# Rounding the heads on ScalarE instead of GpSimd in the heads loop of a conv and mixture-of-experts block

## The chip, the core and the metric

One core of a Trainium2 chip. The metric is the device time of one execution in microseconds, the median of several runs.

## The reference

Two blocks over an image tensor x (32 images, 256 channels, 14x14), all in fp32. Each block has a convolution-like part and a token part, with residual additions:

```python
x = x + L0_conv(ln_c(x))          # three lookup-table convolutions with batch norms
t = tokens(x); t = t + L0_ffn(ln_t(t))    # 32 experts, top 2
x = x + L1_conv(ln_c(x))          # squeeze and excite, 8 gated experts
# L1_ffn: heads of 32 channels, 16 experts of 128 hidden units, top 2
h = ln_t(t) @ Wm + bm
tk = h.reshape(-1, 32)
w = softmax(tk @ expert_emb)
hmid = gelu(einsum('td,edi->tei', tk, W1) + b1)
eo = einsum('tei,eio->teo', hmid, W2) + b2
out = (selected(eo, top2(w)) * top2_weights).sum(1).reshape(...) @ Wo + bo
```

The change lies where `h` is made: it is needed as a sum of two parts in the short matmul format (float32r), the rounded value and the rest.

## The kernel before

The kernel is a row of stages, each a block in which every engine has its own instruction stream and semaphores order them; a stage begins when all engines have ended the one before. The **heads loop** (lines 1729 to 2121) takes the outputs of the first expert layer to the heads of the second. It works on T = 16 chunks of two images (CH = 392 tokens; two channel halves on 128 partitions, so a full tile is 128x784). It is a software pipeline: in step `s` of VectorE, ScalarE and TensorE (s from 1 to 23) each part works on a chunk a fixed number of steps back: `weigh_first` and `weigh_second` (expert outputs times routing weights) on chunk s-1, the first norm (`deviation_1`, `square_1`, `inverse_1`) on s-2, `normalise_1` and the gate's exponent on s-3, `sigmoid_exp` and `excite` on s-4, the second norm on s-5, `normalise_2`, `linear` (h = v @ Wm) and `heads` on s-6, `choose` and `weights_exp` (softmax of the router) on s-7. The order within a step is the order of the calls, written out by hand. On VectorE `choose` stands ahead of `gate_share`, which waits for `gate_exp` of ScalarE, and `excite` and `add_experts` end the step; steps 13 to 20 have pieces of the top-2 routing (L1627 to L1650) at their end.

GpSimd has its own count: in turn c it issues eight indirect gathers for chunk c (`gather`, L1780) and then splits chunk c-8 (`split`, LEAD = 8). A gather of chunk c needs both weighings of chunk c-3 (GB = 3 buffers), the second of which is `weigh_second` in step c-2.

`heads` (ScalarE, L1956) evicts the product of `linear` into `hs`, which has two buffers; so it waits for `lo` of the chunk two back. `split` (GpSimd) makes from it `hs_r[:, 0]`, the rounded value (L1787, semaphore `hi`), and `hs_r[:, 1]`, the rest (L1789, semaphore `lo`). `hs_r` has one buffer. SyncE waits for `lo`, stores both parts to `hs_d` (L1747, semaphore `f_hst`, 32 for each chunk), then waits for `weights_exp` and stores its result. The next stage, which runs the 16 experts, loads `hs_d` first.

Of the kernel before, what the change touches and what calls it, by code (L numbers as in the profile page):

```python
# [24 lines left out]
ACT = mybir.ActivationFunctionType  # L25
# [19 lines left out]
def wait(eng, sem, value):  # L45

    if not (isinstance(value, int) and value <= 0):
        eng.wait_ge(sem, value)
# [33 lines left out]
def build(nc, x, c1T, c2T, c3T, invts, lut1, lut2, lut3, bn1, bn2, bn3, routerT, w_moe,  # L82
          se_w1T, se_b1, se_w2T, se_b2, se_wgT, se_bg, wm, bm, emb, w1, b1, w2, b2, wo, bo, out):
    with ExitStack() as ctx:
# [3 lines left out]
        def sem(name):  # L88
            return nc.alloc_semaphore(name=name)
# [807 lines left out]
        with phase() as c2:  # L897
# [17 lines left out]
            def live(c):  # L915
                return 0 <= c < T

            with nc.Block() as block:
                @block.gpsimd
                def _(eng):  # L920
                    eng.memset(nm[:], 0.0).then_inc(S["one"], 1)
                    eng.wait_ge(S["one"], 1)
                    eng.memset(nm[:].rearrange("p s (q x) -> p (s q) x", x=32)[:, :, 16:18], 1.0).then_inc(S["one"], 1)
                    for t in range(T):
                        wait(eng, S["y"], t + 1)

                        wait(eng, S["nsc"], (t - 1) * 2)
                        eng.tensor_copy(y_r[:, t % 2], y[:, t % 3]).then_inc(S["yr"], 1)
# [747 lines left out]
        def route_store(eng, r, use):  # L1676
            wait(eng, Q["got"], use + 1)
            for c, at_, off, n in GATE_STORES[r]:
                eng.dma_start(wt_d.ap()[c].rearrange("h e n -> (h e) n")[:, at_:at_ + n], wts[:, off:off + n]).then_inc(q_wst, 16)

        H = {k: sem(f"h_{k}") for k in ("w", "set", "scl", "w0", "y", "tr", "x2", "mean1", "dev1", "sq1", "var1", "log1", "rstd1", "n1",
                                        "ys", "gate", "max", "gexp", "hid", "div", "gtr", "gt", "bc", "mul", "w2", "sgx", "sig", "x3",
                                        "mean2", "dev2", "sq2", "var2", "log2", "rstd2", "n2", "lin", "hs", "hi", "lo", "lgd", "mx", "dl", "exp")}
        GB = 3
        h_g = [sem(f"h_g{b}") for b in range(GB)]
        f_hst = sem("f_hst")
# [27 lines left out]
        hs = BIG[:, 2 * T * CH:2 * T * CH + 4 * CH].rearrange("p (u h c) -> p u h c", u=2, h=2)  # L1714
        hs_r = xs.bitcast(F32R)
# [13 lines left out]
        with nc.Block() as block:  # L1729
# [33 lines left out]
            @block.gpsimd  # L1763
            def _(eng):
                eng.memset(embd[:], 0.0).then_inc(H["set"], 1)
                eng.iota(rev_i[:], pattern=[[-1, NE]], base=NE, channel_multiplier=0).then_inc(Q["set"], 1)
                eng.wait_ge(Q["set"], 1)
                eng.tensor_copy(rev16[:], rev_i[:]).then_inc(Q["set"], 1)
                eng.memset(foldm[:], 0.0).then_inc(Q["set"], 1)
                for r in range(4):  # L1770
                    eng.wait_ge(Q["set"], r + 3)

                    eng.affine_select(out=foldm[:], in_=foldm[:], compare_op=ALU.not_equal, fill=1.0,
                                      base=-32 * r, pattern=[[-1, HD]], channel_multiplier=1).then_inc(Q["set"], 1)
                def gather(c):
                    wait(eng, H["w0"], c - GB + 1)
                    wait(eng, H["y"], 2 * (c - GB + 1))
                    for s in range(NSUB):
                        for j in range(2):
                            eng.indirect_dma_start(gath[:, c % GB, 2 * s + j], None, yg_d.ap(),  # L1780
                                                   bass.IndirectOffsetOnAxis(ap=SLOT[:, c * NSUB + s, j:j + 1], axis=0)).then_inc(h_g[c % GB], 16)

                def split(c):
                    wait(eng, H["hs"], c + 1)

                    wait(eng, f_hst, c * 32)
                    eng.tensor_copy(hs_r[:, 0], hs[:, c % 2]).then_inc(H["hi"], 1)  # L1787
                    wait(eng, H["hi"], c + 1)
                    eng.tensor_tensor(hs_r[:, 1], hs[:, c % 2], hs_r[:, 0].bitcast(F32), ALU.subtract).then_inc(H["lo"], 1)  # L1789

                LEAD = 8
                for c in range(T + LEAD):
                    if live(c):
                        gather(c)
                    if live(c - LEAD):
                        split(c - LEAD)
# [115 lines left out]
            @block.scalar  # L1912
            def _(eng):
                def weigh_first(c):
                    wait(eng, h_g[c % GB], (c // GB + 1) * 16 * NSUB * 2)

                    wait(eng, H["tr"], c - 1)
                    for s in range(NSUB):
                        m = eng.activation(yn[:, c % 2, s], gath[:, c % GB, 2 * s], ACT.Copy, scale=P12[:, c * NSUB + s, 0:1])
                    m.then_inc(H["w0"], 1)  # L1920

                def square_1(c):
                    wait(eng, H["dev1"], c + 1)

                    wait(eng, H["var1"], c)
                    eng.activation(sq[:], OUT[:, :, c], ACT.Square).then_inc(H["sq1"], 1)

                def square_2(c):
                    wait(eng, H["dev2"], c + 1)

                    wait(eng, H["var2"], c)
                    eng.activation(sq2[:], vv[:, c % 2], ACT.Square).then_inc(H["sq2"], 1)

                def inverse_1(c):
                    wait(eng, H["var1"], c + 1)

                    wait(eng, H["n1"], c)
                    eng.activation(rs[:], psM[:, 0:CH], ACT.Ln, bias=eps_c[:, 0:1]).then_inc(H["log1"], 1)
                    wait(eng, H["log1"], c + 1)
                    eng.activation(rs[:], rs[:], ACT.Exp, scale=-0.5).then_inc(H["rstd1"], 1)  # L1940

                def inverse_2(c):
                    wait(eng, H["var2"], c + 1)

                    wait(eng, H["n2"], c)
                    eng.activation(rs2, psO[:, 0:CH], ACT.Ln, bias=eps_t[:, 0:1]).then_inc(H["log2"], 1)
                    wait(eng, H["log2"], c + 1)
                    eng.activation(rs2, rs2, ACT.Exp, scale=-0.5).then_inc(H["rstd2"], 1)

                def heads(c):  # L1950
                    wait(eng, H["lin"], c + 1)

                    wait(eng, H["lo"], c - 1)
                    wait(eng, H["lgd"], c - 1)
                    for m_ in range(2):
                        m = eng.activation(hs[:, c % 2, m_], ps4[:, m_, 0:CH], ACT.Identity, bias=bm_s[:, m_:m_ + 1])  # L1956
                    m.then_inc(H["hs"], 1)

                def gate_exp(c):
                    wait(eng, H["max"], c + 1)  # L1960
                    eng.activation(gate[:, 0], gate_ps, ACT.Exp, bias=gs[:, 0:1], accum_out=gs[:, 1:2]).then_inc(H["gexp"], 1)
                    eng.activation(hid[:], hid_ps, ACT.Relu, bias=b1t[:, 0:1]).then_inc(H["hid"], 1)

                def gate_turned(c):
                    wait(eng, H["gtr"], c + 1)
                    eng.activation(gT[:], gt_ps, ACT.Copy).then_inc(H["gt"], 1)

                def sigmoid_exp(c):
                    wait(eng, H["w2"], c + 1)

                    wait(eng, H["sig"], 2 * c)
                    eng.activation(sg[:], sg_ps.rearrange("p (h b) -> p h b", h=2), ACT.Exp, scale=-1.0).then_inc(H["sgx"], 1)

                def weights_exp(c):
                    wait(eng, H["dl"], c + 1)

                    wait(eng, f_wst[c % 2], c // 2 * 16)
                    eng.activation(exf[:, c % 2], dlf[:], ACT.Exp).then_inc(H["exp"], 1)

                eng.wait_ge(H["w"], 16 * 12)  # L1980
                for s in range(1, T + 8):
                    if live(s - 1):
                        weigh_first(s - 1)
                    if live(s - 2):
                        square_1(s - 2)
                    if live(s - 6):
                        heads(s - 6)
                    if live(s - 5):
                        square_2(s - 5)
                    if live(s - 2):  # L1990
                        inverse_1(s - 2)
                    if live(s - 4):
                        sigmoid_exp(s - 4)
                    if live(s - 3):
                        gate_exp(s - 3)
                    if live(s - 3):
                        gate_turned(s - 3)
                    if live(s - 5):
                        inverse_2(s - 5)
                    if live(s - 7):  # L2000
                        weights_exp(s - 7)
# [508 lines left out]
```

## Time and profile before

| | |
|---|---|
| median of 3 runs | 2269.23 us (2260.85 to 2269.43) |
| the profiled execution's own time | 2266.82 us |
| its span, first to last instruction | 2265.1 us |
| heads loop within the span | 1119 to 1412 us |
| busy in the whole span | TensorE 88%, VectorE 59%, ScalarE 56%, GpSimd 41% |
| mean granted TensorE clock | 0.918 |

Starts are microseconds from the first instruction of the span. PE is TensorE, PEld its weight loads, DVE VectorE, ACT ScalarE, POOL GpSimd. L1787 is line 1787 of the kernel before. A granted clock of 1.00 is 2.4 GHz, of 0.50 1.2 GHz. In the rows, tiles stand under the name of the storage they lie in: `hs` in BIG, `hs_r` and the normalised values in xv, the second inverse in `at`. A row that ends in x4 is four instructions in one, with their time from first start to last end; a wait of an engine stands as the idle time before an instruction, with its releaser.

### The profile page before, as it was taken

The page shows a single profiled execution, that of the slowest core. Times are in us where ns is not written, and L with a number is a line of the kernel's source. Part 1 is how long each engine was busy: PE and PEld are TensorE (multiplying, and loading weights), DVE is VectorE, ACT ScalarE, POOL GpSimd, SP SyncE. Part 2 cuts the span into 40 slices and gives each one's busy share as a digit, 9 for nine tenths or more (in the row PEclk, how much of TensorE's full clock was granted, in tenths as well). Part 3 has the DMA queues.
Part 4 walks back from the last instruction along what each step waited for, and adds up shares of the span by engine and source line. Part 5 has one row for each costly group of instructions (what it writes and reads, how often), then busy time and mean ns, then how long its engine had stood idle before and what let it go on. Part 6 is the DMA issues. An engine that isn't in the chain of part 4 may idle for free. (4 is left out here: it accounts for less than half of the span.)

```text
span 2265.1 us, 35460 instructions
## 1 busy us (share of the span) xinstructions
PE 1992.9 (88%) x12482; PEld 1142.5 (50%) x12483; DVE 1326.1 (59%) x2071; ACT 1278.2 (56%) x1634; POOL 933.9 (41%) x700
## 2 busy tenths in 40 slices
PE   6999789999797786388569986999999999999998
PEld 3444455555454565377446654444444444444444
DVE  5666434555455877122258895567676767666643
ACT  2444222222254433022135542999999999999997
POOL 4333111211000577300178841455555555555554
PEclk7999859999899766699869998999999999999999
DMA  2110031221352443377623433898889899999995
GB/s 58 30 30 15 10 107 60 73 66 40 125 182 83 120 137 112 100 209 204 183 73 100 136 104 105 213 231 232 228 227 234 232 233 232 238 231 228 231 238 129
DMA packets 313681, 329.44 MB, mean 145 GB/s; under 512 B 48678, under 2 KB 288886, under 8 KB 313398
## 3 DMA queue, kind: packets, MB, share of 16 engines
q1 hardware_dynamic: 279542, 281.74, 46.9%
q0 software_dynamic: 12288, 25.72, 3.8%
q10 hardware_dynamic: 21696, 19.93, 2.6%
q8 instruction: 95, 1.56, 0.3%
q14 instruction: 60, 0.49, 0.1%
HBM read 227.87 MB, written 99.37 MB: 144 GB/s over the span
## 5 line engine op out<-in xcount | busy, mean ns | idle before, releaser
L2404 ACT ACTIVATE BIG<-psA,b_s 128x1024 f32<-128x1024 f32 x784 | 801.7, 1134 | 36.5 <-PE psA L2339 31.8
L2326 POOL TENSOR_TENSOR BIG<-BIG 128x1024 f32<-128x1024 f32 x147 | 363.4, 2472 | 266.2 <-DVE BIG L2428 265.9
L2339 PE MATMUL psA<-x_r,w_r 128*128 128x512 f32 x1568 | 451.1, 422 | 13.6 <-DMA x_r<-hs_d 12.3
L2428 DVE SCALAR_TENSOR_TENSOR BIG<-psA,b_s,BIG 128x512 f32<-128x512 f32 x392 | 289.3, 748 | 254.8 <-PE psA L2350 231.3
L2339 PEld LDWEIGHTS psA<-x_r,w_r 128*128 128x128 f32 x1568 | 272.4, 189 | 246.5 <-ACT BIG L2404 139.4
L2350 PE MATMUL psA<-BIG,w_s 128*32 128x512 f32 x3136 | 377.1, 598 | 0.7 <-ACT BIG L2404 0.7
L2350 PEld LDWEIGHTS psA<-BIG,w_s 128*32 128x32 f32 x3136 | 85.8, 109 | 187.2 <-issue 121.1
L719 DVE TENSOR_REDUCE b_nm<-psN 112x32 f32<-112x512 f32 x128 | 83.1, 686 | 148.7 <-PE psN L616 148.2
L1201 POOL DMA_INDIRECT xg_d<-xnb,SLOT x128 | 135.2, 1056 | 80.7 <-issue 75.4
L1780 POOL DMA_INDIRECT gath<-yg_d,SLOT x128 | 139.4, 1089 | 38.5 <-issue 36.4
L557 POOL CAST b_pat_r<-BIG 72x3584 fp32r<-72x3584 f32 x16 | 50.7, 3171 | 220.0 <-PE psN L616 213.0
L719 DVE TENSOR_REDUCE a_nm<-psN 98x32 f32<-98x512 f32 x128 | 82.4, 685 | 88.8 <-PE psN L607 88.7
L1563 ACT ACTIVATE xv<-ps 128x512 f32<-128x512 f32 x66 | 39.4, 597 | 160.2 <-PE ps L1523 160.2
L1537 PE MATMUL ps<-BIG,xv 128*128 x528 | 127.1, 384 | 2.5 <-ACT xv L1563 1.9
L2313 POOL TENSOR_TENSOR xv<-xv 128x512 f32<-128x512 f32 x46 | 61.1, 1328 | 120.2 <-DMA xv<-part_d 113.5
L775 ACT ACTIVATE b_exs<-ps 128x1568 f32<-128x1568 f32 x32 | 47.3, 1477 | 104.8 <-PE ps L585 104.8
L580 PE MATMUL ps<-BIG,b_wb 72*128 72x392 f32 x256 | 101.3, 542 | 4.2 <-DVE xv L725 4.2
L1537 PEld LDWEIGHTS ps<-BIG,xv 128*128 128x128 f32 x528 | 96.4, 193 | 14.3 <-issue 3.7
L1578 DVE COPY ex<-ps 128x512 f32<-128x512 f32 x33 | 22.8, 692 | 101.9 <-PE ps L1537 101.9
L1523 PE MATMUL ps<-ident,xv 128*128 128x128 f32 x264 | 41.7, 283 | 42.9 <-DMA xv<-xg_d 26.9
L616 PE MATMUL psN<-b_wb_r,b_pat_r 73*112 73x128 f32 x512 | 70.4, 284 | 9.5 <-POOL b_pat_r L557 8.7
L616 PEld LDWEIGHTS psN<-b_wb_r,b_pat_r 73*112 73x112 f32 x512 | 60.9, 193 | 30.5 <-DVE b_nm L719 13.4
(396 smaller groups left out, 3193.2 us busy)
## 6 DMA issues: line engine op xcount, KB each, us to landing
BIG<-wt_d SPq DMA_DIRECT2D x784, 128.0 KB, 4.1
x_r<-hs_d SPq DMA_DIRECT2D x196, 128.0 KB, 3.8
part_d<-BIG SPq DMA_DIRECT2D x46, 512.0 KB, 5.4
xv<-part_d SPq DMA_DIRECT2D x184, 128.0 KB, 3.3
xg_d<-ex SPq DMA_DIRECT2D x64, 264.0 KB, 3.7
xv<-xg_d SPq DMA_DIRECT2D x66, 256.0 KB, 3.2
BIG<-ypad_d SPq DMA_DIRECT2D x140, 120.0 KB
xv<-x SPq DMA_DIRECT2D x64, 196.0 KB, 2.7
```

The source lines that it names most:

```text
L580: eng.matmul(ps4[:, i, 0:CH], w_, src, start=True, stop=False)
L616: mm = eng.matmul(psN[0:SR, bank, g * 128:(g + 1) * 128], pat_r[0:KR, bank * 4 + g, sub * SR:(sub + 1) * SR], wb_r[0:KR, bank * 4 + g], st ...
L719: eng.tensor_reduce(dst, src, AX.X, ALU.max, negate=True).then_inc(S["max"], 1)
L1201: eng.indirect_dma_start(xg_d.ap(), bass.IndirectOffsetOnAxis(ap=SLOT[:, t * NSUB + s, j:j + 1], axis=0), xnb[:, t % XB, s], None).then_in ...
L1537: m = eng.matmul(psZ[:, u, r * C:(r + 1) * C], xt[:, u, r, h * 128:(h + 1) * 128], w_moe_s[:, bass.ds(e * (2 * C) + h * C, C)], start=(h = ...
L1780: eng.indirect_dma_start(gath[:, c % GB, 2 * s + j], None, yg_d.ap(), bass.IndirectOffsetOnAxis(ap=SLOT[:, c * NSUB + s, j:j + 1], axis=0) ...
L2313: eng.tensor_tensor(f[:, 0:2], f[:, 0:2], f[:, 2:4], ALU.add).then_inc(Q["half"], 1)
L2326: eng.tensor_tensor(gacc[:, w % 2], gacc[:, w % 2], gsum[:, a % 2], ALU.add).then_inc(Q["acc"], 1)
L2339: mm = eng.matmul(psA[FIRST_PAIR[m] % PAIRS_PS][:, b * BLK:(b + 1) * BLK], w1_r[:, m % 16], x_r[:, w % 2, b * BLK:(b + 1) * BLK], start=Tr ...
L2350: mm = eng.matmul(bank_pair(use)[32 * e:32 * e + 32, b * BLK:(b + 1) * BLK], w2_s[:, g % 4 * 4 + e], hid[:, (4 * g + e) % 8, b * BLK:(b + ...
L2404: eng.activation(hid[:, m % 8], psA[FIRST_PAIR[m] % PAIRS_PS][:], ACT.Gelu, bias=b1_s[:, m % 16:m % 16 + 1]).then_inc(Q["gel"], 1)
L2428: eng.scalar_tensor_tensor(out=dst, in0=bank_pair(use)[:, b * BLK:(b + 1) * BLK], scalar=b2_s[:, g % 4:g % 4 + 1], in1=wb[:, g % 3, b * BL ...
```

## The change

The rounding of the heads leaves `split` on GpSimd and becomes a function `high` on ScalarE, an ACT.Copy of the same tile with the same output, with the same two waits: `hs` of the chunk, and the stores of the chunk before. It is called on chunk s-6 in step s, behind `inverse_1(s - 2)` and ahead of `sigmoid_exp(s - 4)`. The subtract stays on GpSimd and waits for `hi` in place of `hs`.

```diff
                 def split(c):
-                    wait(eng, H["hs"], c + 1)
+                    wait(eng, H["hi"], c + 1)

                     wait(eng, f_hst, c * 32)
-                    eng.tensor_copy(hs_r[:, 0], hs[:, c % 2]).then_inc(H["hi"], 1)
-                    wait(eng, H["hi"], c + 1)
                     eng.tensor_tensor(hs_r[:, 1], hs[:, c % 2], hs_r[:, 0].bitcast(F32), ALU.subtract).then_inc(H["lo"], 1)
...
+                def high(c):
+                    wait(eng, H["hs"], c + 1)
+
+                    wait(eng, f_hst, c * 32)
+                    eng.activation(hs_r[:, 0], hs[:, c % 2], ACT.Copy).then_inc(H["hi"], 1)
+
...
                     if live(s - 2):
                         inverse_1(s - 2)
+                    if live(s - 6):
+                        high(s - 6)
                     if live(s - 4):
                         sigmoid_exp(s - 4)
```

## Rows read from the trace of the kernel before

**Rows 1.** Two steps: length, busy us of each engine, granted clock, DMA, GB/s

```profile
1203.30:1216.20 12.90, 12.90 (x71) 8.75 (x70) 10.58 (x22) 7.51 (x18) 9.85 (x11) 1.00 0.26 75
1242.24:1256.38 14.14, 13.40 (x70) 8.89 (x69) 12.14 (x23) 7.43 (x19) 11.73 (x11) 1.00 0.44 139
```

**Rows 2.** Waits, 1189 to 1412: who, for whom, us in total, times, longest

```profile
ACT BIG L1956 <- POOL xv L1789: 26.2, 8, 3.8
...
DVE gs L1830 <- ACT gate L1961: 2.5, 6, 0.5
```

**Rows 3.** GpSimd in order of time: start, duration, what, [idle before, releaser]

```profile
1119.71 1.01 POOL L1780 DMA_INDIRECT gath<-yg_d,SLOT  x1 [0.62 <-issue]
...
1218.36 0.85 POOL L1787 CAST xv<-BIG 128x784 fp32r<-128x784 f32 x1
1219.30 2.46 POOL L1789 TENSOR_TENSOR xv<-BIG,xv 128x784 fp32r<-128x784 f32 x1
...
1247.52 0.85 POOL L1787 CAST xv<-BIG 128x784 fp32r<-128x784 f32 x1
1248.46 1.83 POOL L1789 TENSOR_TENSOR xv<-BIG,xv 128x784 fp32r<-128x784 f32 x1
1250.47 0.98 POOL L1780 DMA_INDIRECT gath<-yg_d,SLOT  x1 [0.18 <-issue]
...
1261.67 0.85 POOL L1787 CAST xv<-BIG 128x784 fp32r<-128x784 f32 x1
...
1318.57 2.45 POOL L1789 TENSOR_TENSOR xv<-BIG,xv 128x784 fp32r<-128x784 f32 x1
1324.87 0.86 POOL L1787 CAST xv<-BIG 128x784 fp32r<-128x784 f32 x1 [3.85 <-DMA hs_d<-xv]
```

**Rows 4.** ScalarE in order of time, steps 7, 8 and 14

```profile
1207.42 1.07 ACT L1956 ACTIVATE BIG<-ps,bm_s 128x392 f32<-128x392 f32 x2 [0.77 <-PE ps L2076]
...
1210.60 0.53 ACT L1940 ACTIVATE rs<-rs 128x392 f32<-128x392 f32 x1
...
1218.67 0.86 ACT L1926 ACTIVATE sq<-BIG 128x784 f32<-128x784 f32 x1 [2.34 <-DVE BIG L1816]
...
1224.16 0.53 ACT L1940 ACTIVATE rs<-rs 128x392 f32<-128x392 f32 x1
...
1309.31 0.53 ACT L1940 ACTIVATE rs<-rs 128x392 f32<-128x392 f32 x1
```

**Rows 5.** VectorE in order of time: normalise_2 (L1860) and weigh_second (L1804)

```profile
1215.28 0.96 DVE L1860 TENSOR_TENSOR xv<-xv,at 128x784 f32<-128x784 f32 x1
...
1221.85 1.66 DVE L1804 SCALAR_TENSOR_TENSOR yn<-gath,P,yn 98x256 f32<-98x256 f32 x4
...
1228.23 0.96 DVE L1860 TENSOR_TENSOR xv<-xv,at 128x784 f32<-128x784 f32 x1
...
1248.47 3.29 DVE L1804 SCALAR_TENSOR_TENSOR yn<-gath,P,yn 98x256 f32<-98x256 f32 x4
...
1284.79 0.96 DVE L1860 TENSOR_TENSOR xv<-xv,at 128x784 f32<-128x784 f32 x1
...
1301.69 0.97 DVE L1860 TENSOR_TENSOR xv<-xv,at 128x784 f32<-128x784 f32 x1
...
1315.82 0.97 DVE L1860 TENSOR_TENSOR xv<-xv,at 128x784 f32<-128x784 f32 x1
```

**Rows 6.** TensorE: order of time, then stretches (busy, clock, DMA, GB/s)

```profile
1302.71 2.90 PE L2076 MATMUL ps<-xv,wm_s 128*128 128x392 f32 x8 [1.44 <-DVE xv L1860]
...
1363.59 4.24 PE L2076 MATMUL ps<-xv,wm_s 128*128 128x392 f32 x8 [1.88 <-DVE xv L1860]
...
1118.00:1134.00 16.00, 0.00 (x0) 0.50 0.67 165
1134.00:1153.00 19.00, 11.83 (x28) 0.50 0.28 79
1364.00:1368.00 4.00, 4.00 (x11) 0.63 0.03 11
```

## The prediction

> **What bounds the loop now.** I read the waits of the heads loop first, then each engine's order of time, then stretches of one step. Steps are the `s` of the engines' loops; a turn of GpSimd is its `c`, which gathers chunk c and splits chunk c-8.
>
> The windows say where each engine stands [rows 1]. In a step before the splits start, TensorE is busy for all of 12.90 us, at clock 1.00 (2.4 GHz). In a step with splits the length is 14.14 us, TensorE has 0.74 us to spare, and GpSimd is the bound, though its busy time (11.73) does not say so: the gathers follow each other with no wait between them but issue. The waits confirm it [rows 2]: ScalarE waits for GpSimd's subtract (L1789) in eight steps, 26.2 us together.
>
> GpSimd's order of time gives the period [rows 3]: rounding at 1247.52, subtract 0.94 us later (1.83 us long), gathers from 1250.47, next rounding at 1261.67. That is 0.94 + 1.83 + 0.18 + 11.20 = 14.15 us. The first gather starts at 1119.71 and 72 of them run without a gap until 1218.36; only then comes the first split. From turn 16 on there are no gathers, and GpSimd waits for others.
>
> **What the change takes away.** 16 roundings on GpSimd. Eight of them (turns 8 to 15) lie in its bound period: 0.94 us each, 7.5 us together, period 13.2. The other eight lie in idle time and give nothing.
>
> **What it adds on ScalarE.** 16 Copies of 128x784. Not in this trace under that name; the nearest row is the Square of the same shape, 0.86 us, and from above the heads' two biased halves, 1.07 us [rows 4]. I take 0.86. It stands behind the first inverse and ahead of gate_exp, and VectorE's gate_share waits for gate_exp. VectorE waits for it in six steps only, 2.5 us together and 0.5 at most [rows 2]; in the others VectorE comes there later, behind `choose`. So the Copy lies mostly under VectorE's own work and I take 0 for it by itself in the recurrence; without that cover it costs 0.86 in each of some 12 steps, 10 us.
>
> **The wait it moves.** This is the main term. `hs_r` has one buffer, so the rounding of chunk c waits for both stores of chunk c-1. These start after `lo`, the subtract of c-1, which stands in GpSimd's turn c+7, behind the gathers of chunk c+7. On GpSimd that wait cost nothing while gathers lay between. On ScalarE the rounding of c stands in step c+6. Before, step s waited (in `heads`) for the end of turn s; now it waits for the end of turn s+1 and for the stores to land. From the subtract's end to the rounding that the landing releases the trace shows 1321.02 (the subtract's end) to 1324.87, 3.85 us [rows 3]. Behind the waiting Copy on ScalarE stand sigmoid_exp, gate_exp, gate_turned, inverse_2 and the next weigh_first; TensorE's gate_turn and VectorE's gate_share wait for them, and with them both engines stop.
>
> **Step 7.** The rounding of chunk 1 is ready when inverse_1 ends, 1211.13 [rows 4]. The store of chunk 0 needs its subtract: gathers end at 1218.36, plus 1.9 us, plus 3.85, gives 1224.2. Stall 13.1 us. Step 8 began on VectorE (normalise_2) at 1215.28 [rows 5]; it will at 1228.4.
>
> **The steps after it.** I write R(s) for normalise_2's start in step s and P(i) for the end of the subtract in turn i, and carry them forward with four offsets:
> - A step without waits: 1215.28 to 1228.23, 12.95 us [rows 5].
> - inverse_1 ends 9.4 us after R (1215.28 to 1224.69) [rows 4, 5]; the rounding starts then, or at P(s+1) + 3.85 if later, and what it waits is added to the step.
> - weigh_second ends 8.2 us after R (1215.28 to 1223.51) [rows 5]; gather(i) needs that of step i-2.
> - A turn is 11.2 + 1.9 us from the start of its gathers.
>
> Two more prices. weigh_second takes 3.29 us instead of 1.66 where it lies beside GpSimd's subtract (1248.47 beside 1248.46) [rows 3, 5]: 1.6 us when they meet, which by the carried times is in every other step. And the clock: with TensorE idle from 1118 to 1134 it stood at 0.50 (1.2 GHz) and stayed there until 1153; an idle gap of 1.88 us ahead of 1363.59 was followed by a mean of 0.63 from 1364 to 1368, and the eight matmuls of `linear` took 4.24 us instead of 2.90 [rows 6]. So I take 2.0 us once after the 13 us stall and 1.4 us after each later wait over 2 us; bounds 0, and 8.7 us for a whole step at 1.2 GHz (24 matmuls of 392 columns, three times linear's eight in 2.90 us, at twice the time).
>
> Carried forward: P(8) 1220.3, P(9) 1233.6. R(8) 1228.4, R(9) 1243.4 (12.95 + 2.0). Step 8's weigh_second ends at 1238.6, later than P(9), so turn 10 starts there: P(10) 1251.7, landed 1255.55, ready 1252.75, wait 2.8, R(10) 1259.1. Step 9's weigh_second meets a subtract and ends at 1253.15: P(11) 1266.25. Step 10 is ready at 1269.9, lands 1270.1: R(11) 1273.65. So on, in pairs: R(12) 1289.2, R(13) 1303.95, P(14) 1311.9. A pair takes 30.3 us, 15.15 a step against 14.14: GpSimd's saved 0.94 is more than given back, because two turns now hang in one cycle (landing 3.85, rest of the step 3.55, weigh_second 8.2, gathers and subtract 13.1, contention 1.6; the clock's 1.4 runs beside these). In step 13 routing adds VectorE work: before, 16.9 us (1284.79 to 1301.69) instead of 14.14 [rows 5], 2.76 more; so R(14) = 1303.95 + 12.95 + 2.76 + 2.4 = 1322.05. From step 14 turn 15 is over, and the stores land before ScalarE wants them; one step more at the old 14.13 gives R(15) 1336.2. Before it was 1315.82 [rows 5]. **Delay 20.4 us.**
>
> **The tail** (steps 15 to 22) is set by VectorE and TensorE before and after. The subtract now follows the Copy at once and lies beside gate_share and excite, up to 1.6 us a step as above; before, the subtract of 1318.57 (2.45 us long instead of 1.83) was already stretched beside VectorE's work [rows 3], so part of this was paid. I take +0.6, bounds -3 and +5. Nothing later in the kernel makes up for the loop: the next stage begins behind a barrier.
>
> Sum: 2266.82 (the profiled execution's own time; span 2265.1) + 20.4 + 0.6 = 2287.8. The median shown is 2269.23, 2.4 above that execution; taking half of it, **2289 us**.
>
> A rule beside the weigh_second row: the trace has 3.29 us beside a subtract and 1.66 without [rows 5]. The Trainium skill (GPSIMD Engine Reference, Specifications) says that GpSimd shares its SBUF interfaces with VectorE and contends with VectorE instructions that have two SBUF inputs, which weigh_second has. The trace agrees. By that rule the price recurs wherever the new order puts the subtract beside such an instruction, and the sum stays 2289; with free overlap and the clock held too it would be 2284.
>
> **Rivals.**
> - *The wait as above, but neither clock nor contention charges.* The same recurrence without 2.0, 1.4 and 1.6 gives R(15) 1331.4, +15.6, 2284. For it: TensorE stays at 1.00 with 0.74 us idle in a step [rows 1]. Against: the gap of 1.88 us [rows 6]. Chance 0.24; my forecast 0.46.
> - *The loop catches up.* If steps ran at GpSimd's 13.2 after the stall, P(15) = 1220.3 + 7 x 13.2 = 1312.7, but step 14 must still wait until 1316.6 where inverse_1 ended at 1309.84 [rows 4]: +6.8, with up to 5 of tail: 2275 to 2280. It needs weigh_second to end 5.9 us after R at most, so that a pair comes to 26.4. Chance 0.12.
> - *TensorE stuck at 1.2 GHz.* 8.7 us in half of seven steps, 30 on top of 13: 2310. It decides if waits above 2 us come in every step instead of every other. For it: from 1134 to 1153 the clock stayed at 0.50 with TensorE busy 11.83 of 19 us; against: 13 us of stall lie ahead of steps in which it has over 12 us of work in 15 [rows 1, 6]. Chance 0.10.
> - *Faster.* One mechanism: the stall in step 7 is under 7.5 us. Then GpSimd's 7.5 us count, and at a stall of 0 with all later waits covered the time is 2261. It needs the first subtract to be reached before 1213, that is, ahead of the gathers of chunk 8. The 72 gathers before 1218.36 stand without a gap and in program order, so I see only a displaced backlog doing this. Chance 0.04.
> - *No effect by other covers*, within 5 us: 0.04.
>
> **From these.** About 0.5% (11 us) is what a measurement of this kernel can tell from no change. Faster 0.04; same: catching up (0.12) and other covers (0.04), 0.16; slower: the first two and the stuck clock, 0.46 + 0.24 + 0.10 = 0.80. The range leaves out the stuck clock and the faster case and takes in catching up's lower end and, above, contention and clock in every step of six instead of every other (three times 1.6 + 1.4, and the tail's 5): 2275 to 2303; the likeliest case's own is 2281 to 2297.
>
> **What the profile after would show.** L1787 gone, 16 Copies of about 0.86 us at a new line on ScalarE. Right: in step 7 a wait of some 13 us of that Copy for the DMA of `hs_d`, TensorE and VectorE idle beside it, clock at 0.50 after; waits of 2 to 3 us in steps 9, 11, 13 and near none between; gathers that wait for VectorE's L1804 in turns 10, 12, 14; step length averaging 15; the loop's last instruction near 1429 instead of 1408. Wrong: if the Copy does not wait for the DMA in step 7, the main term is gone; if steps 8 to 13 take 14.1 or less, the cycle is mis-read; if the tail (step 15 on) shortens by over 3 us, slack I did not see gave time back.

## The result

| | median | runs |
|---|---|---|
| before | 2269.33 us | 4 (2260.85 to 2270.01) |
| changed | 2296.60 us | 4 (2291.44 to 2304.26) |
| ratio | 1.0136 | 95% interval 1.0109 to 1.0163 |

The changed kernel is 1.4% slower, 27 us. The profiled execution took 2291.44 us, its span is 2289.7 us against 2265.1. The heads loop carries all of it: from GpSimd's first gather to the next stage's first load 293.9 us before (1119.71 to 1413.57) and 324.5 after (1116.54 to 1441.02), while what lies ahead of the loop is 3.2 us shorter and what lies behind it 2.8 us.

Lines of the changed kernel are 2 lower from the subtract to `heads` (the subtract is L1787, weigh_second's L1804 is L1802, normalise_2's L1860 is L1858). The new Copy is L1961; behind it lines are 4 to 6 higher (gate_exp is L1965, mean_2 L2042, gate_turn L2063).

Two steps that wait, as in [rows 1]:

```profile
1239.48:1255.72 16.24, 13.40 (x71) 8.95 (x70) 12.53 (x24) 8.61 (x20) 11.46 (x11) 1.00 0.38 118
1270.75:1288.30 17.55, 13.16 (x67) 8.99 (x65) 12.74 (x24) 8.51 (x20) 13.35 (x13) 0.94 0.43 127
```

TensorE's work is the same 13.2 to 13.4 us as before, now in 16.24 and 17.55 us instead of 14.14. No engine's share says what bounds them. The waits of the loop do (who, for whom, us in total, times, longest), beside [rows 2]:

```profile
PE ps L2063 <- DVE gate L1830: 25.4, 9, 11.5
POOL gath L1780 <- DVE yn L1802: 25.2, 7, 7.2
ACT xv L1961 <- DMA hs_d<-xv: 23.8, 5, 11.6
DVE gs L1828 <- ACT gate L1965: 21.1, 6, 11.6
```

The wait of `heads` for GpSimd, 26.2 us before, is not among them any more. In its place stand 23.8 us of the Copy for the stores of `hs_d`, in five steps (7, 9, 11, 13 and 14), and the same wait seen from VectorE (21.1 us) and TensorE (25.4). New is the third: the gathers wait for `weigh_second`. Before, no gather behind the first stood idle for more than 0.31 us.

GpSimd in order of time, as in [rows 3], with its turns 8 to 12:

```profile
1116.54 1.01 POOL L1780 DMA_INDIRECT gath<-yg_d,SLOT  x1 [0.62 <-issue]
...
1213.29 1.85 POOL L1787 TENSOR_TENSOR xv<-BIG,xv 128x784 fp32r<-128x784 f32 x1
...
1226.27 1.85 POOL L1787 TENSOR_TENSOR xv<-BIG,xv 128x784 fp32r<-128x784 f32 x1
1235.34 0.97 POOL L1780 DMA_INDIRECT gath<-yg_d,SLOT  x1 [7.22 <-DVE yn L1802]
...
1246.04 1.86 POOL L1787 TENSOR_TENSOR xv<-BIG,xv 128x784 fp32r<-128x784 f32 x1
...
1260.22 1.86 POOL L1787 TENSOR_TENSOR xv<-BIG,xv 128x784 fp32r<-128x784 f32 x1
1267.23 0.98 POOL L1780 DMA_INDIRECT gath<-yg_d,SLOT  x1 [5.15 <-DVE yn L1802]
...
1278.60 1.86 POOL L1787 TENSOR_TENSOR xv<-BIG,xv 128x784 fp32r<-128x784 f32 x1
```

Up to turn 14 subtracts lie 13 to 14 and 18 to 20 us apart in turn, and the first gather of turns 10 and 12 waits 7.22 and 5.15 us for L1802 (VectorE). ScalarE, as in [rows 4]: the end of the first inverse in step 7, and the Copy in steps 7 to 11.

```profile
1206.88 0.53 ACT L1938 ACTIVATE rs<-rs 128x392 f32<-128x392 f32 x1
1219.02 0.86 ACT L1961 ACTIVATE xv<-BIG 128x784 fp32r<-128x784 f32 x1 [11.61 <-DMA hs_d<-xv]
...
1235.37 0.84 ACT L1961 ACTIVATE xv<-BIG 128x784 fp32r<-128x784 f32 x1
...
1251.59 0.86 ACT L1961 ACTIVATE xv<-BIG 128x784 fp32r<-128x784 f32 x1 [3.27 <-DMA hs_d<-xv]
...
1266.64 0.84 ACT L1961 ACTIVATE xv<-BIG 128x784 fp32r<-128x784 f32 x1
...
1284.17 0.86 ACT L1961 ACTIVATE xv<-BIG 128x784 fp32r<-128x784 f32 x1 [4.68 <-DMA hs_d<-xv]
```

11.61 us of wait in step 7, 3.27 in step 9, 4.68 in step 11; steps 8 and 10 have none. Each wait ends 3.7 to 3.9 us after a subtract (1213.29 + 1.85 = 1215.14 to 1219.02; 1247.90 to 1251.59). VectorE, as in [rows 5]: gate_share of step 7, normalise_2 of steps 8, 9 and 10, and a weigh_second beside a subtract:

```profile
1220.21 0.15 DVE L1828 RECIPROCAL gs<-gs 2x1 f32<-2x1 f32 x1 [11.63 <-ACT gate L1965]
...
1223.16 0.97 DVE L1858 TENSOR_TENSOR xv<-xv,at 128x784 f32<-128x784 f32 x1
...
1239.48 0.97 DVE L1858 TENSOR_TENSOR xv<-xv,at 128x784 f32<-128x784 f32 x1
...
1245.70 3.68 DVE L1802 SCALAR_TENSOR_TENSOR yn<-gath,P,yn 98x256 f32<-98x256 f32 x4
...
1255.72 0.97 DVE L1858 TENSOR_TENSOR xv<-xv,at 128x784 f32<-128x784 f32 x1
```

And TensorE, as in [rows 6]: gate_turn of step 7, mean_2 of steps 7 and 8, then three stretches (length, busy, granted clock, DMA share, GB/s):

```profile
1220.68 0.16 PE L2063 MATMUL ps<-ident,gate 2*8 2x2 f32 x1 [11.54 <-DVE gate L1830]
...
1224.14 2.98 PE L2042 MATMUL psMO<-V,mean_w 128*128 128x392 f32 x4
...
1239.04 1.58 PE L2042 MATMUL psMO<-V,mean_w 128*128 128x392 f32 x4
```

```profile
1212.00:1215.00 3.00, 0.00 (x0) 0.50 0.23 68
1224.00:1227.00 3.00, 3.00 (x6) 0.50 0.35 109
...
1290.00:1293.00 3.00, 3.00 (x5) 0.50 0.30 83
```

TensorE stands still for 11.54 us, the granted clock falls to 0.50 (1.2 GHz), and mean_2 takes 2.98 us; a step later it takes 1.58. At 1290 it is at 0.50 again, after the wait of step 11, and TensorE is busy in all of that stretch.

### The profile page after: what moved, and what is told of

The parts are those of the page before. It is cut to its first block and busy times, and to the rows that moved or that the text cites. A ratio compares the mean times of both kernels' runs of the same rounds, so it can differ in the third digit from the quotient of the medians.

```text
span 2289.7 us, 35475 instructions
## 1 busy us (share of the span) xinstructions
PE 2004.1 (88%) x12482; PEld 1147.5 (50%) x12483; DVE 1329.3 (58%) x2071; ACT 1291.3 (56%) x1650; POOL 912.6 (40%) x684
## 5 line engine op out<-in xcount | busy, mean ns | idle before, releaser
L719 DVE TENSOR_REDUCE b_nm<-psN 112x32 f32<-112x512 f32 x128 | 83.1, 686 | 148.4 <-PE psN L616 147.9
L719 DVE TENSOR_REDUCE a_nm<-psN 98x32 f32<-98x512 f32 x128 | 82.3, 685 | 89.2 <-PE psN L607 89.0
L1537 PEld LDWEIGHTS ps<-BIG,xv 128*128 128x128 f32 x528 | 96.0, 192 | 13.6 <-issue 3.0
```

The lines of the kernel that those rows point to most:

```text
L719: eng.tensor_reduce(dst, src, AX.X, ALU.max, negate=True).then_inc(S["max"], 1)
L1537: m = eng.matmul(psZ[:, u, r * C:(r + 1) * C], xt[:, u, r, h * 128:(h + 1) * 128], w_moe_s[:, bass.ds(e * (2 * C) + h * C, C)], start=(h = ...
```

## The experiments

The loops of all kernels compare best by normalise_2's start on VectorE, in us from the first gather, worked out from each trace; the whole times of one kernel spread by up to 25 us on one chip (29 runs of before, 2253 to 2278), and what lies behind the loop took between 848 and 857 us in the profiles.

| kernel | step 7 | step 8 | step 9 | step 13 | step 15 | loop's length |
|---|---|---|---|---|---|---|
| before | 81.9 | 95.6 | 108.5 | 165.1 | 196.1 | 293.9 |
| changed | 82.0 | 106.6 | 122.9 | 187.8 | 223.2 | 324.5 |
| changed, second profile | 83.6 | 108.9 | 125.4 | 190.2 | 225.7 | 327.4 |
| wait only | 81.2 | 106.5 | 122.7 | 188.8 | 226.1 | 322.2 |
| LEAD 7 | 83.1 | 98.2 | 116.5 | 173.8 | 205.8 | 305.4 |
| LEAD 7, half a subtract | 82.2 | 95.9 | 108.6 | 163.8 | 194.2 | 291.1 |
| own tile | 82.3 | 95.1 | 108.0 | 159.4 | 195.2 | 297.0 |
| own tile, second profile | 84.0 | 97.0 | 109.7 | 161.5 | 195.5 | 295.8 |
| own tile, filled | 85.1 | 98.0 | 111.6 | 166.2 | 199.4 | 300.2 |
| first split early | 81.9 | 96.1 | 120.2 | 185.3 | 222.7 | 324.1 |
| waits filled | 83.2 | 107.3 | 120.9 | 183.5 | 219.8 | 320.2 |
| waits filled, second profile | 82.4 | 107.0 | 120.6 | 183.2 | 219.5 | 319.2 |
| Copy only | 83.5 | 96.3 | 109.2 | 164.5 | 196.8 | 295.4 |

**The wait without the Copy.** The kernel before, with this ahead of `sigmoid_exp` on ScalarE:

```diff
+                def stores_landed(c):
+                    wait(eng, f_hst, c * 32)
...
                         inverse_1(s - 2)
+                    if live(s - 6):
+                        stores_landed(s - 6)
```

> The kernel before, rounding left on GpSimd, with only the new wait (both stores of the chunk before) put on ScalarE behind inverse_1, and no Copy. Theory A (the wait is the cost: step s waits for the end of turn s+1 and a landing): as slow as the changed kernel or up to 8 us slower, 2290 to 2305, since GpSimd's turn keeps its 0.94 us. Rival B (the 0.86 us of Copy on ScalarE, or the new neighbour of the subtract, is the cost): within 5 us of before, 2264 to 2274.

Measured: 2288.67 us against 2263.19, ratio 1.0118 (1.0093 to 1.0143). ScalarE stands still ahead of sigmoid_exp:

```profile
1218.90 0.17 ACT L1975 ACTIVATE sg<-psMO 128x4 f32<-128x4 f32 x1 [12.08 <-DMA hs_d<-xv]
...
1251.72 0.17 ACT L1975 ACTIVATE sg<-psMO 128x4 f32<-128x4 f32 x1 [4.17 <-DMA hs_d<-xv]
```

12.08 us in step 7 and 4.17 in step 9 (the changed kernel has 11.61 and 3.27): its waits, with the rounding still on GpSimd and nothing computed on ScalarE. The wait alone makes the loss; rival B falls.

**LEAD 7.** The changed kernel, each chunk split one turn earlier:

```diff
-                LEAD = 8
+                LEAD = 7
```

> The changed kernel with LEAD 7 in place of 8: chunk c is split in turn c+7, so the rounding in step s waits for turn s, not s+1. Theory A: the wait of 12 us in step 7 shrinks to under 3 us (gathers of turn 7 end near 1207, plus 1.9 plus 3.85 against 1211), waits in steps 8 to 13 vanish or stay under 1.5 us, and GpSimd's turn falls to 13.2: 2260 to 2268. Rival B: the Copy itself costs, 2285 or more.

Measured: 2266.18 us against 2263.19, ratio 1.0022 (1.0005 to 1.0039). The wait in step 7 is 2.20 us and the Copy waits nowhere else: some 25 us of the loss are gone with one digit. But the gain foreseen did not come. Step 8 takes 18.28 us: VectorE waits 4.66 us for TensorE's first mean (1.4 in steps at full clock; the stretch 1216 to 1219 has a granted clock of 0.50, behind the wait of step 7), and the subtract (1231.44) lies beside excite (L1846, four instructions). Step 9 takes 15.46, and steps 10 to 12 take 13.95 each, not 13.2. In these the subtract (1259.34) lies beside gate_share's product of 2x8 elements (L1830), and excite has its own time again:

```profile
1221.67 0.97 DVE L1814 TENSOR_TENSOR BIG<-V,psMO 128x784 f32<-128x784 f32 x1 [4.66 <-PE psMO L2028]
...
1229.81 3.71 DVE L1846 SCALAR_TENSOR_TENSOR V<-BIG,SC,V 128x196 f32<-128x196 f32 x4
...
1247.56 1.42 DVE L1846 SCALAR_TENSOR_TENSOR V<-BIG,SC,V 128x196 f32<-128x196 f32 x4
...
1259.77 1.42 DVE L1830 TENSOR_SCALAR gate<-gate,gs 2x8 f32<-2x8 f32 x1
```

Alone that product takes 0.22 us, so the meeting costs 1.20 us in each of these steps. GpSimd waits 0.46 us for the Copy ahead of each subtract, so its turn does not bound them.

**The rounded value in a tile of its own.** It goes to OUT's columns of chunk c, which excite has used up:

```diff
-                    wait(eng, f_hst, c * 32)
-                    eng.activation(hs_r[:, 0], hs[:, c % 2], ACT.Copy).then_inc(H["hi"], 1)
+                    eng.activation(OUT[:, :, c].bitcast(F32R), hs[:, c % 2], ACT.Copy).then_inc(H["hi"], 1)
```

(SyncE stores from there, and the subtract reads there.)

> The changed kernel, but the rounded value of chunk c goes to OUT's columns of chunk c (used up by then), so the Copy on ScalarE waits for no store; LEAD 8. Theory A: no wait ahead of the Copy in any step, GpSimd's turn 13.2 instead of 14.14 in turns 8 to 15: 7 us faster than before, 2258 to 2265. Rival C (the second store or the GpSimd turn is still bound by something else, TensorE busy 12.9 of 13.2): 2265 to 2270.

Measured: 2267.11 us against 2263.19, ratio 1.0017 (1.0005 to 1.0030); repeated, 1.0019 (1.0001 to 1.0036). Up to step 13 theory A held: no wait of the Copy, steps of 12.6 to 13.1 us, and 5.7 us ahead of before (159.4 against 165.1; 3.6 in the repeat). In steps 13 and 14 nearly all of it is given back (195.2 against 196.1). Routing on VectorE holds up normalise_2, and in step 13 the subtract lies beside one of its instructions (L1631, 0.69 us when alone):

```profile
1292.66 2.33 DVE L1631 TENSOR_TENSOR rz<-BIG,rs 98x512 f32<-98x512 f32 x1
```

TensorE's `linear` therefore starts after 3.21 us of idle time and then takes 5.59 us instead of 2.80, at a clock of 0.50:

```profile
1280.41 2.80 PE L2081 MATMUL ps<-xv,wm_s 128*128 128x392 f32 x8
...
1296.65 5.59 PE L2081 MATMUL ps<-xv,wm_s 128*128 128x392 f32 x8 [3.21 <-DVE xv L1859]
```

```profile
1296.00:1299.00 3.00, 2.35 (x4) 0.50 0.90 296
```

In the second profile of this kernel the same `linear` stood behind more idle time and ran at full clock:

```profile
1295.99 2.90 PE L2081 MATMUL ps<-xv,wm_s 128*128 128x392 f32 x8 [3.56 <-DVE xv L1859]
```

The lead fell there too, from 3.6 to 0.6 us, with L1631 at 2.92 us and excite at 3.78 beside subtracts.

So the relief of GpSimd is real, at most 5.7 us of 2265, and it is lost again. Contention on VectorE stands in both profiles; the fall of the clock behind `linear` in one of them, where it adds to the loss. Nothing of rival C (TensorE's 12.9 us as a floor) is against this: steps of 12.6 to 13.1 us are at that floor.

**Only the first chunk split early.** The changed kernel, with

```diff
+                    if c == LEAD - 1:
+                        split(0)
-                    if live(c - LEAD):
+                    if live(c - LEAD) and c > LEAD:
                         split(c - LEAD)
```

> The changed kernel with only chunk 0 split one turn earlier (turn 7), all others as before. Theory A (the 12 us of step 7 are a lag that the order of the queues demands once, not a single late item): step 7 no longer waits, step 8 waits some 12 us for the store of chunk 1 instead, and the time stays within 4 us of the changed kernel, 2288 to 2298. Rival D (the stall of the first chunk is a one-off that can be removed by itself): 11 to 13 us less than the changed kernel, 2280 to 2285.

Measured: 2294.90 us against 2263.19, ratio 1.0144 (1.0121 to 1.0167). The Copy in steps 7 and 8:

```profile
1207.31 0.86 ACT L1963 ACTIVATE xv<-BIG 128x784 fp32r<-128x784 f32 x1 [1.26 <-DMA hs_d<-xv]
...
1231.36 0.86 ACT L1963 ACTIVATE xv<-BIG 128x784 fp32r<-128x784 f32 x1 [11.20 <-DMA hs_d<-xv]
```

The 11 us only moved from step 7 to step 8 (step 8 of VectorE at 96.1 us, step 9 at 120.2), and step 15 is reached at 222.7 against 223.2. They are no late first item but the lag that the queues' order asks for: rival D falls.

**The waits filled.** The changed kernel, with useless matmuls ahead of TensorE's gate_turn:

```diff
+                    for _ in range({7: 52, 9: 10, 11: 16, 13: 16}.get(s, 0)):
+                        eng.matmul(psO[:, CH:CH + 112], mean_w[:], mean_w[:, 0:112], start=True, stop=True)
                     if live(s - 3):
                         gate_turn(s - 3)
```

> The changed kernel with matmuls of no use (128 rows, 112 columns, into unused columns of a PSUM bank) ahead of TensorE's gate_turn in the steps that wait: 52 in step 7, 10 in step 9, 16 in steps 11 and 13. They keep TensorE busy through the wait and change no dependence. Theory A with a clock price: the granted clock stays at 1.00, the steps after lose their 1.4 to 3.4 us, 5 to 9 us less than the changed kernel. Rival E (the clock's fall lies under the wait for GpSimd and costs nothing at the end): within 3 us of the changed kernel.

Measured: 2291.67 us against 2267.60, ratio 1.0111 (1.0076 to 1.0147). Repeated beside the changed kernel on one chip:

> The changed kernel once more, as the neighbour of the next two on one chip: 1.1 to 1.6% over before. Its profile: waits of the Copy for the stores of 11 to 13 us in step 7 and 2 to 5 us in every second step after, steps of 15 to 17 us in pairs. If the pairs were chance of one execution, steps would be even here.

Changed kernel 2296.16, ratio 1.0129 (1.0105 to 1.0154), same waits and pairs (16.44, 16.24, 15.02, 17.56 us).

> The changed kernel with the useless matmuls in steps 7, 9, 11 and 13, beside the changed kernel itself. From the one profile each (VectorE reached step 15 at 219.8 us from the first gather, against 223.2) the clock is worth 3 to 4 us of the 27; if the clock costs nothing, no difference; if my old price of 1.4 to 2 us after each wait held on the path, 6 to 8 us.

Filled, 2296.36, ratio 1.0127 (1.0101 to 1.0153), its six runs lying between 2286.8 and 2300.7. By whole times this is inconclusive: the intervals hold both no difference and 6 us. The traces are not: the same stretches as above now have a clock of 1.00,

```profile
1224.00:1227.00 3.00, 3.00 (x18) 1.00 0.41 109
...
1290.00:1293.00 3.00, 3.00 (x11) 1.00 0.32 94
```

the waits of the Copy stay (steps 7 and 9 of the first filled profile; the two stretches above are of the second),

```profile
1218.35 0.86 ACT L1961 ACTIVATE xv<-BIG 128x784 fp32r<-128x784 f32 x1 [11.23 <-DMA hs_d<-xv]
...
1249.54 0.86 ACT L1961 ACTIVATE xv<-BIG 128x784 fp32r<-128x784 f32 x1 [4.68 <-DMA hs_d<-xv]
```

and from step 8 to step 15 VectorE takes 112.5 us in both profiles against 116.6 and 116.8. Within the loop the clock is worth 4.2 us, neither 0 nor 6 to 8, and that is by the traces alone. The step after the stall falls from 16.3 to 13.6 us, but step 9 grows from 16.2 to 17.5: about half of what the clock charges in step 8 would be waited off in step 9 anyway.

**The Copy without the rest.** The kernel before, with a Copy of hs more in the change's place, into used-up columns of OUT:

```diff
+                def copy_alone(c):
+                    wait(eng, H["hs"], c + 1)
+                    eng.activation(OUT[:, :, c].bitcast(F32R), hs[:, c % 2], ACT.Copy)
```

> The kernel before, rounding left on GpSimd, with one Copy of hs more on ScalarE in the place of the change, into used-up columns of OUT, waiting only for hs. Prices the 0.86 us of ScalarE by itself. Theory A: under VectorE's work in most steps, 0 to 3 us over before. Rival B: 0.8 us in some 12 steps, 8 to 12 us over before.

Measured: 2269.97 us against 2267.60, ratio 1.0015 (0.9995 to 1.0035); the loop is 1.5 us longer. A Copy takes 0.84 us, and VectorE's wait for gate_exp rises from 2.5 to 5.6 us in total. Theory A holds.

**The own tile, filled in the routing steps.** Matmuls of no use ahead of `linear` in steps 14, 15 and 16, 12, 10 and 6 of them.

> The kernel with the rounded value in OUT's columns, plus matmuls of no use ahead of linear in steps 14 (12), 15 (10) and 16 (6), where routing on VectorE lets TensorE idle 3.2 us and the clock fell to 0.50 (linear 5.59 instead of 2.90 us). If the clock gives back the 5.6 us won up to step 13: 4 to 5 us less than without them, 2258 to 2263 against 2263 for before. If the loss is VectorE's (the subtract beside routing and gate_share): no change.

Measured: 2273.38 us against 2267.60, ratio 1.0023 (1.0004 to 1.0042): not faster. The clock stayed at 1.00 and step 14 fell from 18.19 to 14.88 us, as foreseen; without filling the second profile had 16.49 there, so not all of the fall is the filling's. Steps 13 and 14 together take 33.1 us, against 35.7 and 34.1 without filling and 31.0 before. And in this execution steps 9 to 12 took 13.65 us instead of 12.9, though nothing was changed in them: the subtract lay fully beside normalise_1 (0.97 us alone), here, and only in part in the other. First this kernel, then the own tile without filling:

```profile
1264.51 2.47 DVE L1819 TENSOR_TENSOR BIG<-BIG,rs 128x784 f32<-128x784 f32 x1
```

```profile
1242.98 1.35 DVE L1819 TENSOR_TENSOR BIG<-BIG,rs 128x784 f32<-128x784 f32 x1
```

Nothing in steps 9 to 12 of the program differs between the two, so where the subtract comes to lie is not fixed by their text; how much of the 5.7 us is won seems to differ with it (three profiles).

**Half a subtract.** LEAD 7, with `hs_r[:, 1, 0:1]` in place of `hs_r[:, 1]`: half of the low part is left out.

> The changed kernel with LEAD 7 and GpSimd's subtract on one of the two channel halves only (half of the low part is left out), 0.92 instead of 1.84 us. With LEAD 7 the subtract starts right behind the Copy and lies beside excite (3.71 instead of 1.42 us). If the contention sets the 13.95 us of its steps, the step falls by 0.7 to 1 us in steps 9 to 17: 6 to 9 us less than with LEAD 7. If GpSimd's turn set it, it would fall by 0.92 us in turns 8 to 15, and the same size comes from other steps; if neither, no change.

Measured: 2265.34 us against 2267.60, ratio 0.9993 (0.9971 to 1.0014), against 1.0022 with the whole subtract. The whole loops of the two profiles (305.4 and 291.1 us) do not give the price: the profiled execution of LEAD 7, 2279.65 us, was the slowest of its ten, and step 8 (18.28 and 12.74) had the low clock in one and not in the other. Steps 11 and 12 can be compared. All four have a clock of 1.00 and no wait of the Copy, and take 13.95 us with the whole subtract and 13.13 with half of it, 0.82 less. Beside half a subtract the 2x8 product takes

```profile
1266.98 0.60 DVE L1830 TENSOR_SCALAR gate<-gate,gs 2x8 f32<-2x8 f32 x1
```

0.60 us instead of 1.42, the same 0.82. So contention sets these steps, as the first theory said, but on this product; excite, which I had named, has its 1.42 us in them. Over eight or nine steps that is some 7 us; the two ratios differ by 0.29%, 6.6 us, with intervals of some 4 us either way.

**The own tile, beside the changed kernel.**

> The kernel without the wait (rounded value in OUT's columns), beside the changed kernel: 20 to 28 us less than it if the wait is nearly the whole cost, 10 or less if the Copy and the subtract's new neighbours are half of it. Against before: between -0.2% and +0.3%, with steps 8 to 13 at 12.8 to 13.7 us, depending on whether the subtract lies beside normalise_1.

2273.54 us on the chip where the changed kernel took 2296.16: 22.6 us less, with the Copy and GpSimd's relief kept and only the wait for the stores gone. Against the kernel before on that chip (2267.93) 5.6 us are left, with the contention above and up to 1.5 us of the Copy in them. Not tried was the Copy at another place in ScalarE's order, behind gate_turned for instance, where fewer instructions would stand behind its wait.

No kernel tried is shown faster than the one before.

## Why the prediction was right, and where its sizes were off

The prediction said 2289 us within 2275 to 2303 and slower; measured were 2296.6. The loop itself was further off than this shows: 30.6 us in the profiles for the 21.0 forecast, while the rest of the kernel came out 6.0 us shorter. That rest took 1964 to 1974 us in the profiles of all kernels, so this part of the agreement is luck. By the prediction's steps:

- **The bound before, and what is taken away.** Right: without the wait the steps take 12.6 to 13.1 us (own tile), and GpSimd's 0.94 us come back as 5.7 us by step 13. I forecast 13.2 and 7.5. I did not see that this relief is lost again in the routing steps; in the changed kernel it did not matter.
- **The Copy hides.** Right in size, 0.84 to 0.86 us and 1.5 us for the loop by itself. But "I take 0" was wrong in the steps that wait: there nothing covers it. From a waiting Copy's start to the next normalise_2 (1251.59 to 1255.72) 4.13 us passed instead of my 3.55.
- **The moved wait.** Right, and it is the cause: the wait alone gives the loss, an own tile takes it away. Landing 3.7 to 3.9 us (forecast 3.85). In step 7 the Copy waited 11.61 us, forecast 13.1: the 72 gathers took 96.8 us from the first one's start to the subtract, and 98.7 to the rounding in the profile before, while step 7 began at the same distance (82.0 and 81.9).
- **Waits in every second step.** Right in place (7, 9, 11, 13) and in form (the gathers of turns 10, 12 and 14 wait for `weigh_second`, 7.2, 5.2 and 6.8 us; those between wait too, 1.1 to 2.3, where I had near 0), too small in size: 3.27, 4.68 and 3.28 us for 2.8, 2.6 and 2.4. This is the mis-sized term. Steps 8 to 12 took 16.2 us on average where the working gave 15.1. One round, from the Copy's start in step 9 to that in step 11: 4.13 us to normalise_2 for my 3.55; 10.67 to weigh_second's end (1266.39) for my 9.8 (8.2 and 1.6 of contention); 0.84 until the gather starts, for which I had nothing; 13.23 for gathers and subtract; 3.71 to land. That is 32.6 us for my 30.3. What I said of the 9.8 was also the wrong way round. In step 10, whose weigh_second releases turn 12, it meets no subtract:

```profile
1259.80 0.97 DVE L1814 TENSOR_TENSOR BIG<-V,psMO 128x784 f32<-128x784 f32 x1 [3.11 <-PE psMO L2028]
...
1260.75 2.17 DVE L1818 TENSOR_TENSOR BIG<-BIG,rs 128x784 f32<-128x784 f32 x1
...
1264.72 1.67 DVE L1802 SCALAR_TENSOR_TENSOR yn<-gath,P,yn 98x256 f32<-98x256 f32 x4
```

The low clock makes VectorE wait 3.11 us for the mean instead of 1.42 (step 8 before), and normalise_1 beside the subtract takes 2.17 for 0.97. So the clock stands in the round and does not run beside it; the filled kernels, at full clock, bring the pair of steps from 32.6 us to 31.2 or 31.3.

- **The clock.** Right that it falls and that it costs. By the filled kernel's profiles against the changed kernel's the loop pays 4.2 us for it in steps 8 to 14. "2.0 once and 1.4 after each later wait" was too low for step 8 (16.3 us instead of 13.6 when filled) and took no account of what is waited off in the next step.
- **Contention.** Right, and again low: weigh_second took 3.68 and 3.88 us beside a subtract, not 3.29. The Trainium skill's rule (GPSIMD Engine Reference, Specifications: GpSimd contends with VectorE instructions that have two SBUF inputs) fits these rows too. So do those of normalise_1 (up to 2.7 us for 0.97). The half subtract shows the price on the path, 0.82 us a step for 0.82 us less of subtract.
- **The tail.** Forecast +0.6; step 13 and 14 took 19.0 and 16.4 us where I had 18.1 and 14.1. I had said that from step 14 the stores land before ScalarE wants them; the Copy still waited 0.99 us there, and the 2x8 product took 1.42 us for 0.22 beside the subtract. After step 15 the loop lost 3.5 us more (30.6 in all, 27.1 by step 15), inside the bound of 5.

The sum: 27.1 us by step 15 for 20.4. Step 7 gave 10.9 (forecast 13.1), steps 8 to 14 gave 16.1 (forecast 7.3), the tail 3.5 (0.6). The first two misses are of opposite sign, so the total is closer than its parts. Rival "neither clock nor contention charges" (15.6 us) falls with these numbers. Rival "the loop catches up" did not happen: it asked weigh_second to end 5.9 us after normalise_2, and it ended 9.9 to 11.4 after in steps 8 to 13. "TensorE stuck at 1.2 GHz" did not either; the clock is back at 1.00 within a step.

## What to carry to other kernels

When an instruction is moved to another engine, its buffer wait moves with it, and the price is set by what that wait stands behind in the *other* queues: here a store whose producer lay one turn of eight gathers later than the new place. Count the lag in turns and add up one round of the cycle it closes, with the restart of every queue in it; a lag is paid once at the start and again in each round that it makes longer than the bound, and an own tile, or one turn less of lead, takes it away.

## What the runs showed of the hardware

- A four-part scalar_tensor_tensor of VectorE (98x256, both tensors in SBUF) takes 1.67 us alone and 3.68 to 3.88 beside a 1.86 us subtract of GpSimd, longer by all of the subtract or a little more (1.6 us longer for 1.83 where both started together); a 128x784 multiply takes 0.97 alone and up to 2.7 beside it.
- Size does not protect an instruction of VectorE: a product of 2x8 elements takes 0.22 us alone, 1.42 beside a 1.83 us subtract of GpSimd and 0.60 beside one of 1.01 us. Both subtracts started 0.43 us ahead of it, and it ended within 0.02 us of them.
- An idle time of TensorE can cost once more behind it, and need not: 3.21 us ahead of `linear` were followed by 5.59 us for 2.80 at a clock of 0.50, and in another execution of the same kernel 3.56 us by 2.90 at 1.00.
- A gather that had waited for VectorE started 0.84 us after the last instruction it waited for had ended.
